# Self-attention and router in one loop, and row tiles gathered by a list

### Which function is being tuned?

```python
def _L1_attn_ref(x):
    scores = jnp.einsum('bld,bmd->blm', x, x)
    scores = jax.nn.softmax(scores, axis=1)
    return jnp.einsum('blm,bmd->bld', scores, x)

def _L1_ffn_ref(x, gate_w, w1, w2):        # 8 experts, 2 chosen, 1024 hidden
    gate_logits = jnp.einsum('bnd,de->bne', x, gate_w)
    gate_probs = jax.nn.softmax(gate_logits, axis=-1)
    top_k_probs, top_k_idx = jax.lax.top_k(gate_probs, TOP_K)
    top_k_weights = top_k_probs / jnp.sum(top_k_probs, axis=-1, keepdims=True)
    comb = jnp.sum(jax.nn.one_hot(top_k_idx, E, dtype=x.dtype) * top_k_weights[..., None], axis=2)
    h = jax.nn.gelu(jnp.einsum('bnd,edf->benf', x, w1))
    expert_out = jnp.einsum('benf,efd->bend', h, w2)
    return jnp.einsum('bne,bend->bnd', comb, expert_out)

x = x + _L1_attn_ref(_layernorm(x, axis=-1))
x = x + _L1_ffn_ref(_layernorm(x, axis=-1), L1_ffn_gate_w, L1_ffn_w1, L1_ffn_w2)
```

### What was edited?

Self-attention and the gate's pass become one loop over pairs, in which each engine takes a pair's steps at fixed distances ahead of the step counter. Scores and outputs are products of 64x64 blocks, with no mask, and the rows are scaled by the inverse sums in place of the probabilities. The norm of the router is computed pair by pair, with GpSimd for the root. The normalised rows and the residual go to DRAM pair by pair. The router's running counts are products with a matrix of ones. Instead of scattering rows it makes the list of tokens and weights of each row tile: for each of 32 items (16 tiles, two choices) a product of a one-hot matrix of the place within the row tile with a one-hot matrix of the row tile, tagged with token number or weight. The experts then gather each tile's rows by this list, four tiles ahead, by an indirect DMA. The number of row tiles is rounded up to an even one.

```diff
...
-                    pe.wait_ge(s_xnT, u + 1)
-                    for j in range(PAIR):
-                        for k in range(KC):
-                            mm = nc.tensor.matmul(score_ps[p][:, j * P:(j + 1) * P], xnT[p][:, j, k, :],
-                                                  xnT[p][:, j, k, :],
-                                                  start=k == 0, stop=k == KC - 1)
-                    mm.then_inc(s_score, 1)
-
-                def added(t, p):
-                    pe.wait_ge(s_probs, t + 1)
-                    pe.wait_ge(s_rows, t + 1)
-                    for j in range(PAIR):
-                        mm = nc.tensor.matmul(out_ps[p][:, j * DIM:(j + 1) * DIM], probs[p][:, j, :],
-                                              pair_rows(rows, t, j),
-                                              start=True, stop=True)
-                    mm.then_inc(s_out, 1)
...
-                def scored(u, p):
-                    dve.wait_ge(s_score, u + 1)
-                    nc.vector.tensor_tensor(
-                        masked[p][:, :, :], score_ps[p][:, 0:PAIR * P].rearrange("p (j q) -> p j q", j=PAIR),
-                        block_mask[:, :].unsqueeze(1).to_broadcast([P, PAIR, P]), ALU.add).then_inc(s_masked, 1)
-                    dve.wait_ge(s_masked, u + 1)
-                    nc.vector.tensor_reduce(negpeak[p][:, :], masked[p][:, :, :], AX.X, ALU.max,
-                                            negate=True).then_inc(s_peak, 1)
...
-                for n in range(CHOSEN):
-                    pool.wait_ge(s_slots, n + 1)
-                    for t in range(TILES):
-                        pool.indirect_dma_start(rows, bass.IndirectOffsetOnAxis(slots[:, n, t:t + 1], 0),
-                                                copies[n][:, t, :],
-                                                None).then_inc(s_scattered, 16)
-                pool.wait_ge(s_scattered, 16 * CHOSEN * TILES)
...
+ROW_TILES = -(-((CHOSEN * TOKENS + MOE * (P - 1)) // P) // 2) * 2
+ROWS = ROW_TILES * P
+BELOW_ALL_LOGITS = 1.0e30
+ITEMS = CHOSEN * TILES
+ITEMS_AT_ONCE = 8
+
+
+SELF_ORDER = {
+    "tensor": "out.-2 turn.0 turns.-4 logit.-5 score.0".split(),
+    "scalar": "rows.4 copies.1 keep.0 exp.5 copy.6".split(),
+    "vector": "inv.5 stats.4 aggr.4 norm.7 peak.6 norms.3 add.5".split(),
+    "pool": "eps.-3 rstd.-3".split(),
+}
+
+
+def pairs_in_order(order, step):
+
+
+    for v in range(-PAIRS_OF_TILES, 2 * PAIRS_OF_TILES):
+        for what in order:
+            name, ahead = what.split(".")
+            u = v + int(ahead)
+            if 0 <= u < PAIRS_OF_TILES:
+                step(name, u)
...
+                for u in range(PAIRS_OF_TILES):
+                    sp.wait_ge(s_x, u + 1)
+                    sp.dma_start(pair_of(target, u), pair_of(res.x, u)).then_inc(s_begun, 16)
+                    sp.wait_ge(s_normed, u + 1)
+                    sp.dma_start(pair_of(table, u), pair_of(normed, u)).then_inc(s_rows, 16)
+                sp.wait_ge(s_begun, 16 * PAIRS_OF_TILES)
+                sp.wait_ge(s_rows, 16 * PAIRS_OF_TILES)
...
+                    if what == "eps":
+                        pool.wait_ge(s_aggr, PAIR * (u + 1))
+                        nc.gpsimd.tensor_scalar(var_eps2[:, these], mean_var[:, these, 1], LN_EPS, None,
+                                                ALU.add).then_inc(s_var2, 1)
+                    elif what == "rstd":
+                        pool.wait_ge(s_var2, u + 1)
+                        nc.gpsimd.tensor_tensor(rstd2[:, these], var_eps2[:, these], minus_half[:, these],
+                                                ALU.pow).then_inc(s_rstd2, 1)
+
+                nc.gpsimd.memset(minus_half[:], -0.5).then_inc(s_half, 1)
+                pool.wait_ge(s_half, 1)
+                pool.wait_ge(s_var, 1)
+                nc.gpsimd.tensor_tensor(res.rstd[:, :, 0], var_eps[:], minus_half[:], ALU.pow).then_inc(s_rstd, 1)
+                pairs_in_order(SELF_ORDER["pool"], step)
...
+                    elif what == "score":
+                        pe.wait_ge(s_xnT, u + 1)
+                        after(pe, s_exp, u - 1)
+                        for j in range(PAIR):
+                            for k in range(KC):
+                                for half in halves:
+                                    mm = nc.tensor.matmul(score_ps[p][half, j * SEQ:(j + 1) * SEQ], xnT[p][:, j, k, half],
+                                                          xnT[p][:, j, k, half], start=k == 0, stop=k == KC - 1)
+                        mm.then_inc(s_score, 1)
+                    elif what == "out":
+                        pe.wait_ge(s_exp, u + 1)
+                        pe.wait_ge(s_scaled, u + 1)
+                        after(pe, s_x, u - 1)
+                        for j in range(PAIR):
+                            for half in halves:
+                                mm = nc.tensor.matmul(out_ps[p][half, j * DIM:(j + 1) * DIM], probs[p][half, j, :],
+                                                      scaled[p][half, j, :], start=True, stop=True)
+                        mm.then_inc(s_out, 1)
...
+                tiles = both[:, :, :].rearrange("p t e -> p (t e)")
+                nc.tensor.matmul(place_ps[:, 0:TILES * MOE], before[:], tiles, start=True, stop=False)
+                nc.tensor.matmul(place_ps[:, TILES * MOE:(TILES + 1) * MOE], res.ones[:], both[:, TILES - 1, :],
+                                 start=False, stop=False)
+                for d in range(1, TILES + 1):
+                    upto = TILES + (d > 1)
+                    mm = nc.tensor.matmul(place_ps[:, d * MOE:upto * MOE], res.ones[:], tiles[:, 0:(upto - d) * MOE],
+                                          start=False, stop=d == TILES)
+                mm.then_inc(s_counts, 1)
+                for i in range(ITEMS):
+                    if i % ITEMS_AT_ONCE == 0:
+                        pe.wait_ge(s_place, i // ITEMS_AT_ONCE + 1)
+                    mm = nc.tensor.matmul(inverse_ps[:, 0:2 * ROW_TILES], in_place[:, i, :],
+                                          tagged[:, i, :, :].rearrange("p w t -> p (w t)"), start=i == 0,
+                                          stop=i == ITEMS - 1)
+                mm.then_inc(s_inverted, 1)
...
+                    elif what == "exp":
+                        act.wait_ge(s_peak, u + 1)
+                        after(act, s_out, u - 1)
+                        after(act, s_inverse, u - 1)
+                        for j in range(PAIR):
+                            ins = nc.scalar.activation(probs[p][:, j, :], score_ps[p][:, j * SEQ:(j + 1) * SEQ], ACT.Exp,
+                                                       bias=negpeak[p][:, j:j + 1], accum_out=total[p][:, j:j + 1])
+                        ins.then_inc(s_exp, 1)
+                    elif what == "rows":
+                        act.wait_ge(s_inverse, u + 1)
+                        after(act, s_out, u - 1)
+                        for j in range(PAIR):
+                            ins = nc.scalar.activation(scaled[p][:, j, :], xn[p][:, j, :], ACT.Copy,
+                                                       scale=inverse[p][:, j:j + 1])
+                        ins.then_inc(s_scaled, 1)
...
+                    elif what == "peak":
+                        dve.wait_ge(s_score, u + 1)
+                        after(dve, s_exp, u - 1)
+                        nc.vector.tensor_reduce(negpeak[p][:, :], score_ps[p][:, 0:PAIR * SEQ].rearrange(
+                            "p (j q) -> p j q", j=PAIR), AX.X, ALU.max, negate=True).then_inc(s_peak, 1)
+                    elif what == "inv":
+                        dve.wait_ge(s_exp, u + 1)
+                        after(dve, s_scaled, u - 1)
+                        nc.vector.reciprocal(inverse[p][:, :], total[p][:, :]).then_inc(s_inverse, 1)
+                    elif what == "add":
+                        dve.wait_ge(s_out, u + 1)
+                        nc.vector.tensor_tensor(pair_of(res.x, u), pair_of(res.x, u),
+                                                out_ps[p][:, :].rearrange("p (j d) -> p j d", j=PAIR),
+                                                ALU.add).then_inc(s_x, 1)
+                    elif what == "stats":
+                        dve.wait_ge(s_x, u + 1)
+                        for j in range(PAIR):
+                            nc.vector.bn_stats(pair_rows(res.stats, u, j), pair_rows(res.x, u, j)).then_inc(s_stats, 1)
+                    elif what == "aggr":
+                        dve.wait_ge(s_stats, PAIR * (u + 1))
+                        for j in range(PAIR):
+                            nc.vector.bn_aggr(pair_rows(mean_var, u, j), pair_rows(res.stats, u, j)).then_inc(s_aggr, 1)
+                    elif what == "norms":
+                        dve.wait_ge(s_rstd2, u + 1)
+                        for j in range(PAIR):
+                            t = PAIR * u + j
```

(87 more changed lines are left out.)

346 lines of the change are left out of this document (117 added, 229 removed).

### What did one profiled run look like?

The page is one execution under the profiler, slowest core; times in us unless marked ns, Lnnn a source line. Parts: engine busy times, 40 slices in busy tenths (PEclk is TensorE's granted clock), DMA queues, the critical chain, the costliest instruction groups (busy, mean ns, idle before and its releaser), DMA issues. The chain is left out here.

```text
span 1957.1 us, 44492 instructions
## 1 busy us (share of the span) xinstructions
PE 1716.8 (88%) x17430; PEld 1281.7 (65%) x17430; DVE 1020.2 (52%) x2765; ACT 576.5 (29%) x1344; POOL 288.6 (15%) x335
## 2 busy tenths in 40 slices
PE   4999999589997659999999997999998540999997
PEld 2767676489996535555555543777776440999997
DVE  3666666356673445666666664666666630111111
ACT  2545555234442111000000002555554320111111
POOL 1010100146553000000000001101010005122212
PEclk9999999689998769999999998999999755999999
DMA  3101010600000010000000001110132043666662
GB/s 107 34 23 34 24 39 21 172 3 3 3 3 8 1 30 1 0 0 0 0 0 0 0 0 33 34 32 26 34 109 88 21 137 117 203 179 184 184 173 73
DMA packets 63074, 104.45 MB, mean 53 GB/s; under 512 B 7728, under 2 KB 40624, under 8 KB 62896
## 3 DMA queue, kind: packets, MB, share of 16 engines
q1 hardware_dynamic: 55744, 93.48, 15.2%
q0 software_dynamic: 7152, 8.43, 2.6%
HBM read 86.22 MB, written 16.59 MB: 53 GB/s over the span
## 5 line engine op out<-in xcount | busy, mean ns | idle before, releaser
L1252 PE MATMUL switch_m_ps<-switch_held_wqkv,switch_xnT 128*128 128x384 f32 x1024 | 358.8, 489 | 1.0 <-ACT switch_xnT L1292 1.0
L1252 PEld LDWEIGHTS switch_m_ps<-switch_held_wqkv,switch_xnT 128*128 128x128 f32 x1024 | 189.8, 191 | 139.8 <-issue 45.1
L1331 DVE SCALAR_TENSOR_TENSOR switch_qkv<-switch_m_ps,held_route,switch_qkv 128x384 f32<-128x384 f32 x240 | 148.1, 617 | 115.5 <-PE switch_m_ps L1252 114.8
L1793 PEld LDWEIGHTS moe_h_ps<-moe_xsT,moe_w 128*128 128x128 f32 x1248 | 146.5, 193 | 1.9
L385 PE MATMUL x_turn_ps<-res_ident,x_probs 128*128 128x128 f32 x1024 | 143.7, 276 | 4.1 <-DVE x_probsT L523 2.4
L1793 PE MATMUL moe_h_ps<-moe_xsT,moe_w 128*128 128x128 f32 x1248 | 146.6, 276 | 0.0
L1357 DVE SCALAR_TENSOR_TENSOR res_x<-switch_o_ps,held_route,res_x 128x256 f32 (+1 forms) x256 | 123.8, 484 | 34.8 <-PE switch_o_ps L1279 19.7
L1803 PE MATMUL moe_y_ps<-moe_held_w,moe_hiddenT 128*128 x624 | 141.0, 379 | 0.0
L385 PEld LDWEIGHTS x_turn_ps<-res_ident,x_probs 128*128 128x128 f32 x1024 | 118.7, 141 | 32.0 <-issue 19.5
L357 PE MATMUL x_stage_ps<-x_ctxT,x_weights_wk 128*128 128x512 f32 x256 | 130.5, 634 | 7.7 <-ACT x_queries L433 3.0
L1279 PE MATMUL switch_o_ps<-switch_held_wo,switch_headT 128*128 128x512 f32 x256 | 130.2, 602 | 0.6 <-ACT switch_headT L1312 0.4
(11 more groups left out here) (273 smaller groups left out, 2601.3 us busy)
## 6 DMA issues: line engine op xcount, KB each, us to landing
moe_w<-in_L_ffn_w SPq DMA_DIRECT2D x39, 1024.0 KB, 4.9
x_ctxT<-in_ctx_T SPq DMA_DIRECT2D x32, 512.0 KB, 3.9
moe_held_w<-in_L_ffn_w SPq DMA_DIRECT2D x1, 8192.0 KB, 29.0
rows<-gate_zeros SPq DMA_DIRECT2D x1, 5031.0 KB, 20.0
moe_xs<-rows SPq DMA_DIRECT2D x39, 129.0 KB, 2.1
res_x<-in_x SPq DMA_DIRECT2D x2, 1024.0 KB, 6.9
switch_held_wo<-in_L_ffn_o_proj SPq DMA_DIRECT2D x1, 2048.0 KB, 17.7
out<-res_x SPq DMA_DIRECT2D x1, 2048.0 KB, 24.8
```

The costliest lines, as they stand in the source:

```text
L1252: mm = nc.tensor.matmul(m_ps[e % M_BANKS][:, 0:3 * FFN_HEAD], xnT[p][:, k, :], wqkv[:, e, k, :], start=k == 0, stop=k == KC - 1)
L1331: ins = nc.vector.scalar_tensor_tensor(qkv[p][:, :], product, weight, qkv[p][:, :], ALU.mult, ALU.add)
L1793: mm = nc.tensor.matmul(h_ps[n][:, f * P:(f + 1) * P], w1[j % EXPERT_WEIGHTS][:, k, at:at + P], xsT[j % 2][:, k, :], start=k == 0, stop=k ...
```

### How long did it take before?

| what | us |
|---|---|
| three timed runs | 1960.45 median (1959.63 to 1964.77) |
| the profiled execution, its own time | 1959.35 |
| its span in the trace | 1957.1 |
| self-attention's first instruction (statistics of the norm) | 1516.41 |
| self-attention's last instruction on the vector engine begins | 1557.92 |
| vector engine takes the gate's logits | 1593.54 |
| first scatter / last scatter begins | 1610.10 / 1649.81 |
| first hidden product of the experts | 1663.71 |

### What happened to the run time?

The edit saved 2.4% of the run time.

The changed kernel takes 1915.85 us (median, 1912.74 to 1917.5) against 1961.7 us before: a ratio of 0.9763 with a 95% interval of 0.9744 to 0.9782, so 45.9 us or 2.4% faster. The profiled execution's span went from 1957.1 to 1913.3 us.

What follows compares the result with a forecast made beforehand. It took TensorE to bound the joint loop (5 to 6 us a pair) and the experts (7.25 us a tile); products begin 44 us earlier, a fortieth tile gives 7 back: 1960 - 44 + 7 = 1923 us, range 1904 to 1942.

Steps and rivals of the forecast that it cites:

- Scatters gone: Before the experts: removing the 32 scatters with their landing and the block's end takes about 46 us off the path.
- The start of the gathers: Between finished lists and the experts' products: the first gather adds some 5 us, so products begin near 1619.
- The joint loop: Self-attention and gate in one loop: about 60 us against 77 before, 17 us saved.
- TensorE at 5 to 6 us a pair: Joint loop: estimated TensorE time per pair, with twice as many score and output products and the gate's beside them.
- the 60 us of the loop: Joint loop's total: TensorE's pairs, 15 us to fill and drain, 3 us of start; ends at about 1577.
- filling and draining: Joint loop: 15 us added to fill and drain the longer pipeline.
- the full clock as a case of its own: Joint loop and routing: if the clock is full there, the total is some 12 us less.
- The routing: Logits to lists: grows to 36 us from counting products, one-hot products and vector engine steps, lists standing at 1613.
- The experts: Experts' stretch: stays bound by TensorE at 7.25 us a tile, with 40 tiles in place of 39.
- the fortieth tile: Experts' stretch: 40 tiles in place of 39 give 7 us back.
- The way to slower: Experts on GpSimd: scatter-adds waiting behind gathers make a tile some 9 us, total about 1990 us; slower overall 0.04.

### Why was the prediction right in its size, and where its steps missed?

**The main cause.** The kernel became 45.9 us faster (1961.7 to 1915.85 us) by two gains that are nearly independent: a joint loop of self-attention and gate in place of two passes, and lists with gathers in place of scatters. The joint loop of self-attention and gate, put in alone with the old scatters kept, makes it 28.5 us faster (1932.2 us): the logits come 48 us after the first norm statistics in place of 77. The lists and gathers, put in alone behind the old passes, make it 13.7 us faster (1947.7 us): they take away 43 us in which TensorE waited for 32 scatters issued one after the other, and give back 18 us in the longer routing and 9 us in the experts' stretch, 7.25 of them for a fortieth row tile. The forecast of 1923 us was 7 us too high, inside its range of 1904 to 1942, and it was so near because errors on both sides cancel in part.

**Scatters gone: right.** The prediction took the 32 scatters, their landing and the block's end as about 46 us on the path. From the first scatter (1610.10 us) to the first load of a row tile (1656.36) the kernel before took 46.3 us. From the first scatter to the first hidden product the kernel before took 53.4 us; from the finished lists the changed one takes 10.0.

**The start of the gathers: mis-sized.** Some 5 us from the lists to the products were forecast, 10.0 were measured: about 2.1 us until GpSimd's first gather begins (1600.71 to 1602.81), 1.5 us for that one, and 5.88 us in which the second gather lands, beside three loads of expert weights of 1 MB; the transposes take the rest. TensorE does both first tiles' transposes ahead of the first hidden product, so it is the second gather that counts.

**The joint loop: mis-sized by 12 us, the clock above all.** The step that failed is "TensorE at 5 to 6 us a pair (twice as many score and output products, the gate's beside them)", and with it the 60 us of the loop; 48.0 were measured. From the first pair's score products to the last one's a pair took 3.77 us on average: 4.75 us at a granted clock of 0.50 (1.2 GHz), which holds until the fourth pair, then 3.2 to 4.0 us at 1.00 (2.4 GHz), and 3.44 once self-attention's three steps on TensorE and the gate's two are all in the loop. So the eight pairs took some 12 us less than forecast and filling and draining some 11 us in place of 15, while the start took 6.6 us in place of 3: the first transposes waited for the last of seven small table loads, longer than for the norm's root on GpSimd.

```profile
1523.46 1.12 PE L1493 MATMUL self_turn_ps<-res_ident,self_xn 128*128 128x128 f32 x4 [8.69 <-DMA self_token<-in_token]
```

The timelines show what the products cost. In that of the kernel before, one pair's score and output products at half clock and then at full clock:

```profile
1531.84 2.07 PE L1432 MATMUL self_score_ps<-self_xnT 128*128 128x128 f32 x8 [0.69 <-ACT self_xnT L1452]
1533.70 1.91 PE L1441 MATMUL self_out_ps<-self_rows,self_probs 128*128 x4
...
1540.79 1.16 PE L1432 MATMUL self_score_ps<-self_xnT 128*128 128x128 f32 x8 [1.17 <-ACT self_xnT L1452]
1541.79 1.03 PE L1441 MATMUL self_out_ps<-self_rows,self_probs 128*128 x4
```

and in that of the changed kernel the same products at either clock:

```profile
1532.87 1.12 PE L1502 MATMUL self_score_ps<-self_xnT 128*64 128x64 f32 x16 [0.69 <-ACT self_xnT L1560]
1533.92 1.97 PE L1511 MATMUL self_out_ps<-self_scaled,self_probs 64*64 64x256 f32 x8
...
1540.82 0.69 PE L1502 MATMUL self_score_ps<-self_xnT 128*64 128x64 f32 x16
...
1541.76 1.08 PE L1511 MATMUL self_out_ps<-self_scaled,self_probs 64*64 64x256 f32 x8 [0.26 <-issue]
```

Twice as many instructions cost less, not more: 16 score instructions on half the array's columns take 0.69 us where 8 whole ones took 1.16, and 8 output instructions on a quarter of the array take 1.08 us where 4 whole ones took 1.03. The Trainium skill has this in TensorEngine Tiling (Array Packing), section Key Properties: "Different tiles can execute LdWeights and Matmul in parallel". By that rule, the trace agrees: two instructions of 64x256 on different quarters take the time of one of 128x256 on the whole array, at either clock. No run here tells this apart from a block that needs less time by itself.

But this is the smaller part. With 128x128 scores and the mask put back TensorE was busy for 3.73 us of a pair, 0.3 more than with blocks. At half clock its share in the joint loop would be some 6.5 us a pair, an estimate: 4.07 us busy with self-attention's three steps in one of the first periods, and 2.45 us for the gate's two steps in a pass of their own. So 5 to 6 us is near what half clock would have given, and 3.44 is what full clock gave. The prediction had the full clock as a case of its own, worth some 12 us in loop and routing together; it came in most of the loop and not in the routing. No run held the joint loop at half clock.

The windows of the changed kernel (busy us of PE, PE's weight loads, DVE, ACT and POOL, then the granted clock) show what sets the period:

```profile
1540.57:1543.86 3.29, 2.97 (x34) 1.99 (x33) 3.20 (x12) 2.66 (x9) 0.94 (x2) 1.00 0.47 159
1544.78:1548.23 3.45, 3.45 (x42) 2.82 (x41) 3.36 (x13) 2.56 (x10) 0.94 (x2) 1.00 0.50 169
1548.23:1551.67 3.44, 3.44 (x42) 2.81 (x41) 3.12 (x12) 2.65 (x10) 1.10 (x2) 1.00 0.43 145
```

In the first of them, a period before the gate's products have begun, the vector engine is the busier one, at 3.3 us. With the gate's products in the loop the records leave TensorE no idle time, at 3.44 us a pair, and the vector engine waits in between (0.29 us at 1548.60, 0.56 at 1552.40). So TensorE was the right engine in the forecast, with the vector engine close behind it. With the 128x128 scores and the mask put back it is the vector engine that paces: up to 4.06 us a pair, TensorE waiting 0.32 us of them for it, and the kernel took 1920.3 us, 4.5 us more.

**Why one loop is shorter than two passes.** With the same steps run as two passes the kernel took 1928.8 us, and the stretch from the first norm statistics to the logits 63.8 us, 15.8 more than in the joint loop. The gate's steps cost 2.45 us a pair by themselves and 0.1 to 0.3 us in the gaps of self-attention. A part of this is TensorE's clock: granted 0.50 (1.2 GHz) in the pass of transposes and gate products alone, 1.00 (2.4 GHz) in most of the joint loop. With unread products of 128x512 added ahead of that second pass and in it, the clock was 1.00 there, and a pair's own steps took 1.24 us. Without the time of the added products the pass came to 11.0 us in place of 21.8. So by that estimate (TensorE taken as the only limit) the clock is worth at most 10.7 of the 15.8 us, and overlap at least 5.

In all that stretch fell by 29.2 us, from 77.1 to 48.0. The other 13.4 us are there in two passes too, and the traces place them. The wait between self-attention's last product and the gate's first transposes fell from 7.9 to 3.6 us, 4.3 less. From there to the logits it is 21.8 us in place of 28.4, 6.7 less: a pair's transposes now stand ahead of the last pair's gate products, for a period of 2.45 us in place of 3.51, both at half clock. Self-attention itself gives 2.4: it begins 3.8 us later, with the table loads, and is 6.2 us shorter from its first transposes to its last product. How much of these 6.2 us the missing mask gives was not tried in two passes; in the joint loop whole tiles and mask lengthened the stretch by 5.2 us, 0.9 of them at the start.

**The routing: right.** The forecast was 36 us from logits to lists; 35.9 were measured. Of its terms, the 36 counting instructions took 7.9 us (8 forecast), the 64 one-hot instructions 13.9 us (15 forecast), both at half clock, and the vector engine's steps between them some 14 us (13 forecast).

**The experts: right.** 7.25 us a tile before and after, and the fortieth tile costs what was forecast: with 39 tiles the kernel took 1909.5 us, 6.3 us less. Not in the forecast were 1.1 us for the first hidden products, 9.31 us in place of 8.20, whose first 3 us ran at a granted clock of 0.50 in place of 0.62.

**The way to slower did not come about.** It was that scatter-adds would wait behind gathers on GpSimd, at 9 us a tile. GpSimd needs about 1.6 us for a scatter-add and 1.0 us for a gather in each 7.25 us, and then waits for TensorE's next tile; the gathers are issued four tiles ahead, so landing times of about 5 us (5.1 in the median) are hidden.

The terms come to 1923 - 12 (loop) + 4 (start of the gathers) + 2 (first hidden products and the end) = 1917 us, inside the measured runs' 1912.74 to 1917.5.

### What carries over to other kernels?

Two passes over the same tiles that each wait on round trips between engines are worth joining even where no work is saved: count what each engine needs for a pair in both together, at the clock that TensorE will have there, and the largest of these, not the sum of the passes, is the new period (3.44 us here, where TensorE at half clock would have needed some 6.5 by estimate). When a product is cut to the blocks that matter, size it from measured blocks of that shape; here blocks cost TensorE 0.3 us a pair less than whole tiles though there were twice as many, and they saved the vector engine a mask of 0.42 us. When a serial chain of DMAs is replaced by arithmetic, set the arithmetic's own chain against it at the clock that it will run at: here 43 us fell and 19 us came.

### What did the runs show of the hardware?

- In the pass of transposes and small gate products alone TensorE was busy for 20.23 of 22 us at a granted clock of 0.50 (1.2 GHz), after 3.6 us of waiting. With products of 128x512 added, in that wait too, it was busy for 21.64 of 22 us at 1.00 (2.4 GHz). The Trainium skill, in TensorE: Matmul & The Clock Gate, Part 1, says that the throttled state is the default and activity releases it. The second stretch agrees; in the first the clock stayed low although the engine was busy.
- The same 32 counting instructions took 6.97 us at a clock of 0.50 in the changed kernel and 5.12 us in the kernel with 128x128 scores, where the mean clock from 1575 to 1583 us was 0.71. A difference of 1.9 us between two kernels in a stretch that the edit did not touch can be the clock alone.
- Beside three weight loads of 1 MB each, the second gather of 128 rows of 1 KB took 5.88 us from its issue to landing.
- The pair-by-pair root on GpSimd (a power of -0.5 on 128x2 values) took 0.72 to 0.88 us in the joint loop and was hidden; the first one, on 128x16, took 2.91 us, and the vector engine waited 3.10 us for it before the first pair. TensorE's first transposes did not start with that pair's rows but with the last table's landing, at 1523.46 us, so a faster root alone would not have moved them.
